# A fused attention and FFN kernel: top-value subtraction moved from VectorE to GpSimd, low halves of the FFN weights made through PSUM, and the order of the work on four engines written anew

## The chip, the cores and the metric

The kernel runs on one core of one Trainium2 chip. The metric is the device time of one execution in microseconds (us), the median of three runs. TensorE (PE) multiplies, VectorE (DVE), ScalarE (ACT) and GpSimd (POOL) do the elementwise work, and SyncE (SP) issues the DMAs. GpSimd has no access to PSUM in this kernel: each of its operands lies in SBUF.

## The reference, cut to what matters

`x` is 2048 tokens by 256 features. There are 16 heads of 16 features, 64 latent keys, the 4 largest logits of 64 per head and token, an FFN of width 688, and FFN weights that are indices into a table of 16 values.

```python
def _L0_attn_ref(hidden_states, Wq, bq, Wk, bk, Wv, bv, Wo, bo, latent_keys):
    Q = (hidden_states @ Wq.T + bq).reshape(b, t, H, HD).transpose(0, 2, 1, 3)
    V = (hidden_states @ Wv.T + bv).reshape(b, t, H, HD).transpose(0, 2, 1, 3)
    latent = latent_keys.reshape(L, H, HD)
    attn_logits = jnp.einsum('bhtd,lhd->bhtl', Q, latent) / math.sqrt(HD)
    topk_logits, topk_idx = jax.lax.top_k(attn_logits, K_TOP)
    attn_weights = jax.nn.softmax(topk_logits, axis=-1)
    ...
    weighted = jnp.einsum('bhtk,bhtkd->bhtd', attn_weights, selected)
    attn_output = (weighted + V).transpose(0, 2, 1, 3).reshape(b, t, d)
    return attn_output @ Wo.T + bo

def _L0_ffn_ref(x, lut, gate_idx, up_idx, down_idx):
    gate = _ghost_linear(x, gate_idx, lut)      # x @ lut[gate_idx].T
    up = _ghost_linear(x, up_idx, lut)
    h = jax.nn.silu(gate) * up
    return _ghost_linear(h, down_idx, lut)

x = x + _layernorm(_L0_attn_ref(_layernorm(x), ...))
x = x + _layernorm(_L0_ffn_ref(_layernorm(x), ...))
```

## The kernel before, in words

The 2048 tokens are worked in G = 8 groups of 256, each of two tiles (t = 0, 1) of 128 tokens. Every engine has a program of its own: a list of calls, written out by hand, to small helpers such as `top(g, t, k)` or `gate_up(g, f)`. An engine runs its list strictly in this order; semaphores tie the engines to each other. So the order of the calls is the schedule, and a call whose input is late holds up all that stands behind it on its engine.

Products that need more than one pass of rounded fp32 (`fp32r`) are split: each operand is kept as a high part (a rounded copy) and a low part (what the rounding left), and `split3` adds three products, high by high, high by low and low by high. A low part is made in two ways. On DVE it is a subtraction, low = value − high, reading the value from PSUM and the high part from SBUF (`low`, `biased_low`, `ffn_weights_lo`). Or `take_off` on PE multiplies the high part by a negative identity (`neg`) and adds it to the value that still stands in the PSUM bank; ACT then copies what is left (`x_rest` and `xT_lo`, `q_rest` and `q_lo`, `attn_rest` and `attn_lo`).

FFN weights. The indices come in NP = 9 pieces of up to 512 columns (`load_indices`, three buffers on SP's queue). For piece i, ACT's `convert(i)` (L789) makes a bf16 copy `rep`, DVE's `one_hot(i, s)`, s = 0 to 3 (L1197), compares it with four table positions each, and PE's `look_up(i, s)` (L444, 12 matmuls) turns the one-hot rows into weights in a PSUM bank. There are two such banks (`bank_of`, GU0 and GU1), used in turn, and the same two are used by `gate_up` later. ACT's `ffn_weights_hi(i)` (L799, L801) writes `fhi`, and DVE's `ffn_weights_lo(i)` (L1217, L1096) subtracts `fhi` from the bank and writes `flo`. `look_up(i + 2, 0)` waits for `flo` of piece i, and `gate_up(0, 0)` for all nine. For the pieces with columns of the down matrix, DVE's `centre_down` (L1206) finds their means.

Attention of a group. POOL normalises (`norm_x`), PE transposes (`turn_x`) and forms `q` and `logits` in the banks LP0 and LP1, ACT copies the logits to `lg[t]`, 16 heads of LROW = 68 columns: 64 logits, and 4 pads of 3e38. DVE's `top(g, t, k)`, k = 0 to 3 (L1144), finds for four heads each the 8 largest, which are the 4 pads and the 4 largest logits. `mark(g, t, k)` (L1153) replaces them by a mark in `marked[t]`, over 68 columns. Each head's largest logit is then taken from the other three and itself by DVE's `shift_top(g, t)` (L1159, 64 columns), and from all 64 logits by POOL's `shift(g, t)` (L1700, 1024 columns). ACT forms the exponentials of both (`top_exps`, `exps`), DVE sums the four and inverts the sum (`sums`, `reciprocals`, L1165, L1169), POOL scales (`scale_exps`, L1707), and DVE's `probs` (L1174) keeps the values where a mark stands. PE transposes them (`turn_probs`), ACT copies them (`probs_turned`), PE multiplies by the latents (`weigh`), adds `v`, and `attn_out` follows.

FFN of a group. After the second normalisation (`add_attn`, L1119, `norm_residual`, `turn_residual`, `rT_hi` on ACT, `rT_lo` on DVE), six chunks f = 0 to 5: PE's `gate_up(g, f)` (up to 12 matmuls, L297 to L299), ACT's `tanh` (L774), DVE's `gate` (L1181) and `hidden` (L1189), ACT's `h_hi` (L690), POOL's `h_lo` (L1714), and PE's `down(g, f)` (6 matmuls). `add_down` and `store` end the group.

So the program has three stretches: the weights are made beside the attention of groups 0 to 2; then attention runs beside the FFN of earlier groups; at the end the FFN of the last groups runs alone.

## Time and profile before

| what | us |
|---|---|
| median of 3 runs | 276.75 |
| lowest, highest run | 276.48, 278.96 |
| the profiled execution | 278.7 |
| its span in the trace | 276.9 |

The profiled execution took 1.8 us more than its span; that is what lies around the span. It lies within the three runs' spread, 1.95 us above their median. Busy shares of the span: PE 83%, DVE 81%, ACT 61%, POOL 56%. The shares are means over the three stretches, so they are to be read stretch by stretch. In a row of a group, "x256 | 51.5, 210" means 256 instructions, 51.5 us busy in all and 210 ns mean of one. Neighbours on an engine overlap a little in the records: one's start comes some 0.08 us before the end of the one ahead.

### The profile page before, as it was taken

To read this page: it belongs to the slowest core of one execution; us is meant where nothing else is said; L and a number is where in the kernel's file an instruction comes from. 1 tells how busy PE (TensorE), PEld (TensorE's weight loads), DVE (VectorE), ACT (ScalarE), POOL (GpSimd) and SP (SyncE) were. 2 spreads that over 40 slices of the span, in tenths; PEclk is the share of its full clock that TensorE was granted. 3 is DMA by queue.
4 is the path that set the end of the run, shared out by engine and by line. 5 is a ranking of instruction groups with operands and counts; after the bars stand their busy time and mean duration, and the time that the engine had idled before them with its cause. 6 is when DMAs were issued, how large, how long until landed. Compare 5 with 4: busy or idle time off the path is not lost.

```text
span 276.9 us, 6188 instructions
## 1 busy us (share of the span) xinstructions
PE 228.5 (83%) x2088; PEld 189.6 (68%) x2088; DVE 224.5 (81%) x1094; ACT 167.7 (61%) x373; POOL 154.4 (56%) x181
## 2 busy tenths in 40 slices
PE   0397663487987799998979999989899999999982
PEld 0163531033643499988878988979798898898981
DVE  4347999999998989989999999889979995336341
ACT  1539663547764576757677876684678385545441
POOL 6130543413547038977786797486677669238351
PEclk9999977559999799999999999999999999999997
DMA  7999998602000000000100000010001000101011
GB/s 167 237 211 274 247 220 185 153 22 57 0 4 2 0 2 2 2 0 0 41 1 2 25 14 2 4 38 2 2 0 40 0 5 0 40 0 38 4 38 38
DMA packets 8100, 14.69 MB, mean 53 GB/s; under 512 B 1283, under 2 KB 7045, under 8 KB 7045
## 3 DMA queue, kind: packets, MB, share of 16 engines
q1 hardware_dynamic: 8068, 14.30, 21.8%
q8 instruction: 16, 0.26, 0.4%
q14 instruction: 16, 0.12, 0.2%
HBM read 12.20 MB, written 2.10 MB: 52 GB/s over the span
## 4 chain that ended last, share of the span: by engine, by line
DVE 34%; PE 30%; POOL 16%; ACT 10%; issue 8%; DMA 1%; POOLq 0%; DVEq 0%; ACTq 0%
DVE marked L1153 10%; DVE m L1144 5%; DVE hot L1197 5%; PE GU L444 4%; POOL pr L1707 4%; DVE e L1159 3%; PE GU L297 3%; PE GU L299 3%; PE GU L298 3%; POOL rn L1682 2%; PE Y L297 2%; POOL hlo L1714 2%; ACT rep L789 2%; PE X L384 2%; ACT squares_r L750 2%
## 5 line engine op out<-in xcount | busy, mean ns | idle before, releaser
L1153 DVE MATCH_REPLACE8 marked<-m,lg 128x68 f32<-128x68 f32 x256 | 51.5, 210 | 0.0
L297 PE MATMUL GU<-rThi,fhi 128*128 128x256 f32 x176 | 50.5, 287 | 1.0 <-DVE gates L1189 1.0
L298 PE MATMUL GU<-rTlo,fhi 128*128 128x256 f32 x176 | 49.5, 281 | 0.0
L299 PE MATMUL GU<-rThi,flo 128*128 128x256 f32 x176 | 49.4, 281 | 0.0
L1714 POOL TENSOR_TENSOR hlo<-gates,hhi 128x256 fp32r<-128x256 f32 (+1 forms) x48 | 36.7, 768 | 22.4 <-ACT hhi L690 22.3
L1700 POOL TENSOR_TENSOR pr<-lg,m 128x1024 f32<-128x1024 f32 x16 | 31.4, 1963 | 28.7 <-DVE m L1144 27.4
L444 PE MATMUL GU<-hot,pick 128*32 128x512 bf16 (+1 forms) x432 | 33.2, 443 | 16.9 <-DVE hot L1197 16.9
L1707 POOL TENSOR_TENSOR pr<-pr,r 128x1024 f32<-128x1024 f32 x16 | 31.2, 1948 | 23.3 <-DVE r L1169 22.8
L1144 DVE MAX8 m<-lg 128x8 f32<-128x68 f32 x256 | 38.0, 214 | 0.4 <-ACT lg L718 0.4
L297 PEld LDWEIGHTS GU<-rThi,fhi 128*128 128x128 f32 x176 | 33.2, 188 | 2.3 <-DVE gates L1189 1.8
L444 PEld LDWEIGHTS GU<-hot,pick 128*32 128x32 bf16 x432 | 11.4, 109 | 33.6 <-DVE hot L1197 17.1
L298 PEld LDWEIGHTS GU<-rTlo,fhi 128*128 128x128 f32 x176 | 33.1, 188 | 0.2
L299 PEld LDWEIGHTS GU<-rThi,flo 128*128 128x128 f32 x176 | 33.2, 188 | 0.0
L1197 DVE TENSOR_SCALAR hot<-rep 128x2048 bf16<-128x2048 bf16 (+1 forms) x36 | 26.8, 750 | 5.3 <-ACT rep L789 5.3
L297 PE MATMUL Y<-fhi,hhi 128*128 128x256 f32 x96 | 29.2, 304 | 2.4 <-POOL hlo L1714 1.5
L690 ACT ACTIVATE hhi<-gates 128x256 fp32r<-128x256 f32 (+1 forms) x48 | 20.0, 417 | 17.0 <-DVE gates L1189 16.8
L1181 DVE SCALAR_TENSOR_TENSOR gates<-gates,GU 128x256 f32<-128x256 f32 (+1 forms) x48 | 19.7, 410 | 12.5 <-ACT gates L774 12.2
L774 ACT ACTIVATE gates<-GU 128x256 f32<-128x256 f32 (+1 forms) x48 | 18.3, 381 | 16.3 <-PE GU L299 16.0
L298 PE MATMUL Y<-flo,hhi 128*128 128x256 f32 x96 | 27.0, 282 | 0.0
L299 PE MATMUL Y<-fhi,hlo 128*128 128x256 f32 x96 | 27.0, 281 | 0.0
L1174 DVE SCALAR_TENSOR_TENSOR pr<-marked,pr 128x1024 f32<-128x1024 f32 x16 | 22.5, 1406 | 2.4 <-POOL pr L1707 2.1
L1189 DVE TENSOR_TENSOR gates<-gates,GU 128x256 f32<-128x256 f32 (+1 forms) x48 | 19.8, 412 | 4.4 <-POOL hlo L1714 3.7
(126 smaller groups left out, 621.8 us busy)
## 6 DMA issues: line engine op xcount, KB each, us to landing
idx<-idx_in SPq DMA_DIRECT2D x32, 256.0 KB, 10.6
out<-idx SPq DMA_DIRECT2D x8, 256.0 KB, 2.1
x<-x_in SPq DMA_DIRECT2D x1, 1024.0 KB, 17.8
x<-x_in SPq DMA_DIRECT2D x2, 256.0 KB, 5.1
x<-x_in SPq DMA_DIRECT2D x1, 512.0 KB, 14.1
idx<-idx_in SPq DMA_DIRECT2D x4, 128.0 KB, 3.0
pT<-wq_in SPq DMA_DIRECT2D x1, 256.0 KB, 6.5
pT<-lb_in SPq DMA_DIRECT2D x1, 256.0 KB, 6.9
```

The costliest lines, as they stand in the source:

```text
L297: pe.matmul(out, lh, rh, start=first, stop=False, skip_group_check=True)
L298: pe.matmul(out, lh, rl, start=False, stop=False, skip_group_check=True)
L299: return pe.matmul(out, ll, rh, start=False, stop=last, skip_group_check=True)
L444: last = pe.matmul(bank_of(i)[b * RB:(b + 1) * RB, 0:w], pick[:, s, p, :], hot[:, s, b, 0:w], start=s == 0 and p == 0, stop=s == STEPS - 1 ...
L690: return act.activation(dst, src, ACT.Copy).then_inc(done, 1)
L1144: last = dve.max(m8[t][:, h, :], lg[t][:, h, :])
L1153: last = dve.match_replace(marked[t][:, h, :], m8[t][:, h, :], lg[t][:, h, :], MARK)
L1174: dve.scalar_tensor_tensor(pr[t][:, :, :], marked[t][:, :, 0:L], MARK, pr[t][:, :, :], ALU.is_equal, ALU.mult).then_inc(s_pr, 1)
L1197: dve.tensor_scalar(hot[:, s, :, 0:w], rep[i % 2][:, :, 0:w], float(NB * s), None, ALU.is_equal)\
L1700: pool.tensor_tensor(pr[t][:, :, :], lg[t][:, :, 0:L], m8[t][:, :, K_TOP:K_TOP + 1].broadcast_to([P, H, L]), ALU.subtract)\
L1707: pool.tensor_tensor(pr[t][:, :, :], pr[t][:, :, :], r4[t][:, :].rearrange("p (h a) -> p h a", a=1).broadcast_to([P, H, L]), ALU.mult)\
L1714: pool.tensor_tensor(hlo[0:rows, f, :], h32[0:rows, f % 2, :], hhi[0:rows, f, :].bitcast(F32), ALU.subtract).then_inc(s_hlo, 1)
```

## The change

1. `shift_top` leaves DVE's program and stands in POOL's, each time ahead of `shift` of the same tile. With it come two waits against overwriting: `top_exps` waits for the sums of the group before, and `reciprocals` for `scale_exps` of the group before.
2. `ffn_weights_lo` leaves DVE. PE's new `weights_rest(i)` takes the high part off in the bank (one matmul of up to 512 columns), and ACT's new `ffn_weights_lo(i)` copies what is left.
3. `marked[t]` has 64 columns instead of 68, and `mark` reads 64. The pads are then no longer among what it searches; the 4 logits still are. `mark(g, t, 0)` now waits for `probs` of the same tile in the group before; for this the one semaphore `s_pr` became one for each tile.
4. The call lists of PE, ACT, DVE and POOL are written in another order. SP's is as before. `stationaries` and `lut_parts` come ahead of the first normalisation, `convert` and `one_hot` of the first three pieces come earlier, and `moments_x(3)` (statistics of groups 4 to 7) comes later.

```diff
-        marked = [sb(f"marked{t}", [P, H, LROW]) for t in range(NT)]
+        marked = [sb(f"marked{t}", [P, H, L]) for t in range(NT)]
...
             def turn_probs(g, t):
-                pe.wait_ge(s_pr, NT * g + t + 1)
+                pe.wait_ge(s_pr[t], g + 1)
...
+            def weights_rest(i):
+                a, w = PIECES[i]
+                if i == 0:
+                    pe.wait_ge(s_neg, 1)
+                if i + 1 == NP:
+                    pe.wait_ge(s_pad, 1)
+                pe.wait_ge(s_fhi, i + 1)
+                take_off(bank_of(i)[:, 0:w], fhi[:, a:a + w], s_fng)
...
             look_up(1, 3)
+            look_up(2, 0)
             q(1)
+            weights_rest(1)
+            q_rest(1)
             v(0)
...
+            def ffn_weights_lo(i):
+                a, w = PIECES[i]
+                cut, blocks = down_blocks(i)
+                rows = P if i + 1 < NP else TAIL
+                act.wait_ge(s_fng, i + 1)
+                if cut:
+                    last = act.activation(flo[:, a:a + cut], bank_of(i)[:, 0:cut], ACT.Copy)
+                for f, lo in blocks:
+                    last = act.activation(flo[0:rows, a + lo:a + lo + D], bank_of(i)[0:rows, lo:lo + D], ACT.Identity,
+                                          bias=nm_d[0:rows, f:f + 1])
+                last.then_inc(s_flo, 1)
...
             def top_exps(g, t):
                 act.wait_ge(s_e4, NT * g + t + 1)
+                after(act, s_s4, NT * (g - 1) + t + 1)
...
                 if k == 0:
                     dve.wait_ge(s_top, NT * g + t + 1)
+                    after(dve, s_pr[t], g)
                 for h in range(4 * k, 4 * k + 4):
-                    last = dve.match_replace(marked[t][:, h, :], m8[t][:, h, :], lg[t][:, h, :], MARK)
+                    last = dve.match_replace(marked[t][:, h, :], m8[t][:, h, :], lg[t][:, h, 0:L], MARK)
...
-            def shift_top(g, t):
-                dve.wait_ge(s_top, NT * g + t + 1)
-                dve.tensor_tensor(e4[t][:, :, :], m8[t][:, :, K_TOP:2 * K_TOP],
-                                  m8[t][:, :, K_TOP:K_TOP + 1].broadcast_to([P, H, K_TOP]), ALU.subtract)\
-                   .then_inc(s_e4, 1)
...
                 dve.wait_ge(s_s4, NT * g + t + 1)
+                after(dve, s_sc, NT * (g - 1) + t + 1)
...
-            def ffn_weights_lo(i):
-                a, w = PIECES[i]
-                cut, blocks = down_blocks(i)
-                rows = P if i + 1 < NP else TAIL
-                dve.wait_ge(s_fhi, i + 1)
...
+            def shift_top(g, t):
+                pool.wait_ge(s_top, NT * g + t + 1)
+                after(pool, s_w4, NT * (g - 1) + t + 1)
+                pool.tensor_tensor(e4[t][:, :, :], m8[t][:, :, K_TOP:2 * K_TOP],
+                                   m8[t][:, :, K_TOP:K_TOP + 1].broadcast_to([P, H, K_TOP]), ALU.subtract)\
+                    .then_inc(s_e4, 1)
```

What stands in a row on the engines, at three places. In these rows `m_0` and `e_0` are `m8` and `e4` of tile 0, and `m_1` is `m8` of tile 1.

DVE before, group 1, tile 0, from the third `top` on (L1144 is `top`, L1197 `one_hot`, L1153 `mark`, L1159 `shift_top`, L1217 `ffn_weights_lo`):

```order
L1144 MAX m_0<-lg 128x8 x4
L1197 TENSOR_SCALAR hot<-rep 128x2048
L1144 MAX m_0<-lg 128x8 x4
L1197 TENSOR_SCALAR hot<-rep 128x2048
L1153 MATCH_REPLACE marked<-m_0,lg 128x68 x4
L1159 TENSOR_TENSOR e_0<-m_0 128x64
L1153 MATCH_REPLACE marked<-m_0,lg 128x68 x4
L1197 TENSOR_SCALAR hot<-rep 128x2048
L1153 MATCH_REPLACE marked<-m_0,lg 128x68 x4
L1217 TENSOR_TENSOR flo<-GU,fhi 128x512
```

DVE now, the same tile, from the third `top` on (L1185 is `top`, L1234 `one_hot`, L1195 `mark`):

```order
L1185 MAX m_0<-lg 128x8 x4
L1234 TENSOR_SCALAR hot<-rep 128x2048
L1185 MAX m_0<-lg 128x8 x4
L1234 TENSOR_SCALAR hot<-rep 128x2048
L1195 MATCH_REPLACE marked<-m_0,lg 128x64 x4
L1234 TENSOR_SCALAR hot<-rep 128x2048
L1195 MATCH_REPLACE marked<-m_0,lg 128x64 x4
L1234 TENSOR_SCALAR hot<-rep 128x2048
L1195 MATCH_REPLACE marked<-m_0,lg 128x64 x4
L1234 TENSOR_SCALAR hot<-rep 128x2048
```

The subtraction and the low half of a piece are gone, and a `one_hot` now stands behind each quarter of `mark`.

POOL before, group 1, tile 0 (L1700 is `shift`, L1707 `scale_exps`, L1673 and L1676 `rstds`):

```order
L1700 TENSOR_TENSOR pr<-lg,m_0 128x1024
L1707 TENSOR_TENSOR pr<-pr,r_0 128x1024
L1673 TENSOR_SCALAR ve_a<-ss_a 128x2
L1676 TENSOR_TENSOR rstd_a<-ve_a,half 128x2
L1673 TENSOR_SCALAR ve_r<-ss_r 128x2
```

POOL now, the same tile (L1706 is `shift_top`, L1699 `shift`, L1713 `scale_exps`, L1672 and L1675 `rstds`):

```order
L1706 TENSOR_TENSOR e_0<-m_0 128x64
L1699 TENSOR_TENSOR pr<-lg,m_0 128x1024
L1672 TENSOR_SCALAR ve_a<-ss_a 128x2
L1675 TENSOR_TENSOR rstd_a<-ve_a,half 128x2
L1713 TENSOR_TENSOR pr<-pr,r_0 128x1024
```

The small subtraction stands ahead of `shift`, and `rstds("a", 0)` has moved ahead of `scale_exps(1, 0)`.

PE before, at the end of `attn_out(1)`, with `q_rest(3)` (L311) and the first matmuls of `gate_up(0, 0)`:

```order
L297 MATMUL X<-whi,ahi 128x256
L298 MATMUL X<-wlo,ahi 128x256
L299 MATMUL X<-whi,alo 128x256
L311 MATMUL LP<-qhi,neg 128x512
L297 MATMUL GU<-rThi,fhi 128x256
L298 MATMUL GU<-rTlo,fhi 128x256
```

PE now, at the end of `q(3)`, with `weights_rest(8)` and `q_rest(3)` (both L312) and the first matmuls of `gate_up(0, 0)`:

```order
L298 MATMUL LP<-xThi,whi 128x256
L299 MATMUL LP<-xTlo,whi 128x256
L300 MATMUL LP<-xThi,wlo 128x256
L312 MATMUL GU<-fhi,neg 128x256
L312 MATMUL LP<-qhi,neg 128x512
L298 MATMUL GU<-rThi,fhi 128x256
L299 MATMUL GU<-rTlo,fhi 128x256
L300 MATMUL GU<-rThi,flo 128x256
```

The last `weights_rest` stands right ahead of `q_rest(3)` and `gate_up(0, 0)`; what PE does ahead of `gate_up(0, 0)` is else the same set of calls as before.

## Rows read from the trace of the kernel before

**Rows 1.** Windows by stage: span, busy us (instructions) per engine, TensorE clock, DMA share, GB/s

```profile
0.00:20.97 20.97, 9.75 (x78) 5.77 (x80) 9.00 (x37) 7.72 (x12) 7.59 (x23) 1.00 0.94 206
20.97:101.30 80.33, 56.77 (x624) 33.13 (x623) 76.05 (x341) 49.56 (x76) 29.75 (x23) 0.85 0.43 100
101.30:229.20 127.90, 121.42 (x1054) 111.96 (x1053) 120.41 (x674) 89.25 (x223) 95.05 (x99) 1.00 0.03 10
229.20:272.00 42.80, 40.57 (x339) 38.79 (x338) 18.20 (x45) 20.87 (x63) 21.08 (x35) 1.00 0.06 19
272.00:277.00 5.00, 0.00 (x0) 0.00 (x0) 0.88 (x2) 0.33 (x2) 0.89 (x2) 0.69 0.16 52
```

**Rows 2.** Page: the span of the profiled execution

```profile
span 276.9 us, 6188 instructions
```

**Rows 3.** Waits of TensorE, 0 to 101.3 us: waiter, releaser, us in total, times, longest

```profile
PE GU L444 <- DVE hot L1197: 16.9, 9, 3.4
```

**Rows 4.** Timeline, DVE and POOL, 48 to 58 us: start, duration, engine, line, operation

```profile
48.78 1.94 POOL L1700 TENSOR_TENSOR pr<-lg,m 128x1024 f32<-128x1024 f32 x1
54.21 1.90 POOL L1707 TENSOR_TENSOR pr<-pr,r 128x1024 f32<-128x1024 f32 x1 [3.50 <-DVE r L1169]
...
49.15 1.65 DVE L1159 TENSOR_TENSOR e<-m 128x64 f32<-128x64 f32 x1
...
54.53 2.13 DVE L1197 TENSOR_SCALAR hot<-rep 128x2048 bf16<-128x2048 bf16 x1
...
57.12 0.67 DVE L1197 TENSOR_SCALAR hot<-rep 128x2048 bf16<-128x2048 bf16 x1
```

**Rows 5.** Groups by form, DVE: line, operation, count, busy us, mean ns, idle before

```profile
L1153 DVE MATCH_REPLACE8 marked<-m,lg 128x68 f32<-128x68 f32 x256 | 51.5, 210 | 0.0
...
L1144 DVE MAX8 m<-lg 128x8 f32<-128x68 f32 x256 | 38.0, 214 | 0.4 <-ACT lg L718 0.4
...
L1119 DVE SCALAR_TENSOR_TENSOR x<-X,rstd_a,x 128x256 f32<-128x256 f32 x16 | 7.0, 478 | 4.8 <-POOL rstd_a L1676 4.8
...
L1217 DVE TENSOR_TENSOR flo<-GU,fhi 128x512 fp32r<-128x512 f32 x5 | 3.4, 673 | 3.8 <-ACT fhi L799 3.8
...
L1096 DVE SCALAR_TENSOR_TENSOR flo<-GU,nm_d,fhi 128x256 fp32r<-128x256 f32 x5 | 2.2, 476 | 0.0
```

**Rows 6.** Groups by form: the nearest rows for what is added on POOL, PE and ACT

```profile
L1700 POOL TENSOR_TENSOR pr<-lg,m 128x1024 f32<-128x1024 f32 x16 | 31.4, 1963 | 28.7 <-DVE m L1144 27.4 <-PE LP L364 1.2
...
L1714 POOL TENSOR_TENSOR hlo<-gates,hhi 128x256 fp32r<-128x256 f32 x40 | 30.9, 776 | 15.4 <-ACT hhi L690 15.4
...
L789 ACT ACTIVATE rep<-idx,nv 128x2048 bf16<-128x2048 int32 x8 | 16.0, 1998 | 6.0 <-DVE hot L1197 6.0
...
L311 PE MATMUL LP<-qhi,neg 128*128 128x512 f32 x8 | 3.2, 405 | 0.0
...
L799 ACT ACTIVATE fhi<-GU 128x512 fp32r<-128x512 f32 x5 | 3.0, 592 | 0.7 <-PE GU L444 0.6
L1673 POOL TENSOR_SCALAR ve_d<-ss_d 128x2 f32<-128x2 f32 x8 | 2.5, 313 | 4.2 <-ACT squares_d L750 4.2
...
L801 ACT ACTIVATE fhi<-GU,nm_d 128x256 fp32r<-128x256 f32 x5 | 2.2, 477 | 2.8 <-DVE nm_d L1209 2.8
```

**Rows 7.** View of line 1159: count, duration ns min/median/max, first and last start

```profile
L1159 DVE TENSOR_TENSOR e<-m x16: 207/834/1647, 28.3 to 221.5; 128x64 f32<-128x64 f32 x16
```

**Rows 8.** Windows of line 1159 alone: stretch, length, busy us (instructions), clock, DMA

```profile
0.00:101.30 101.30, 4.49 (x5) 0.88 0.54 122
101.30:277.00 175.70, 8.26 (x11) 0.99 0.04 13
```

**Rows 9.** Timeline: first `gate_up` matmul; last `probs`; last TensorE matmul

```profile
101.32 0.28 PE L297 MATMUL GU<-rThi,fhi 128*128 128x256 f32 x1
...
227.99 1.23 DVE L1174 SCALAR_TENSOR_TENSOR pr<-marked,pr 128x1024 f32<-128x1024 f32 x1 [0.52 <-POOL pr L1707]
...
271.17 0.28 PE L299 MATMUL Y<-fhi,hlo 128*128 128x256 f32 x1
```

950 lines of the change are left out of this document (475 added, 475 removed).

## The prediction

> **What bounds the kernel now.** I read the windows first, cut where TensorE (PE) changes what it does: 20.97 us (the first low half of a weight piece), 101.3 us (the first `gate_up`), 229.2 us (the last `probs` is done), 272 us (PE is done) [rows 1, 9]. The reader is to compare the busy columns. From 20.97 to 101.3 VectorE (DVE) is busy 76.05 of 80.33 us and PE 56.77: DVE is the bound. The view of waits says the same from PE's side: 16.9 us of PE's idle time there end with a `one_hot` of DVE [rows 3]. From 101.3 to 229.2 both are full, PE 121.42 of 127.9 and DVE 120.41. From 229.2 to 272 PE has 40.57 of 42.8 us and DVE 18.2. So the span is a sum along PE:
>
> 101.3 (start of `gate_up(0, 0)`) + 121.42 + 40.57 (PE's work behind it) + 6.48 + 2.23 (PE idle behind it) + 4.9 (from 272 to the end of the span, 276.9, with no PE) = 276.9 [rows 1, 2].
>
> The lists of PE hold the same calls ahead of `gate_up(0, 0)` before and after the change, but for the nine `weights_rest`. So PE's work behind it stays 162.0 us. Two numbers can change: the start S of `gate_up(0, 0)`, and the idle time I behind it, now 8.7 us.
>
> **Part 1, what DVE loses ahead of S.** Five `shift_top` lie ahead of 101.3 us, 4.49 us [rows 8]. Neighbours overlap by 0.08 us, which leaves 4.1. The low halves: five whole ones 3.4 us, five blocks 2.2 [rows 5], and one of 256 columns and one short block, together about 0.9 by the row of 476 ns; 6.5 in all, less twelve overlaps of 0.08, makes 5.5. Into the same stretch of DVE's list move `add_attn(1)`, two instructions of 478 ns [rows 5], 0.9, and one more quarter of a `top`, four of 214 ns less the overlaps, 0.5. (`moments_x(3)` comes later than before, but still ahead of S, so it counts the same.) Net 4.1 + 5.5 - 0.9 - 0.5 = 8.2 us less.
>
> The marks over 64 columns: DVE takes 673 ns for 512 columns and 478 ns for 256 [rows 5], 0.76 ns a column, so 3 ns for each mark, 0.2 us for the 80 ahead of S and 0.5 behind it. The bounds are nothing and 4/68 of 210 ns, 12 ns each, 1 and 2 us. I take 3 ns, as it comes from the slope.
>
> DVE also stood idle 3.8 us in front of its first low half, because this waited for ACT's `fhi` [rows 5]. That instruction is gone, and `convert(1)` now stands ahead of it in ACT's list. But the next `one_hot` needs `convert(1)`, and this still waits behind `q_hi(0)`. Bounds 0 and 3.8; I take 2.5, as `convert` no longer waits for `q_lo` and `fhi`.
>
> **Part 2, what comes back on DVE.** `shift_top` has 64 columns and lasts between 207 and 1647 ns, median 834 [rows 7]. The timeline shows why: the one at 49.15 us takes 1.65 and ends at 50.80, just behind POOL's `shift`, which ends at 50.72. The `one_hot` at 54.53 takes 2.13 where another takes 0.67, and ends 0.55 behind POOL's `scale_exps` at 56.11 [rows 4]. So these two forms stand still while POOL runs a long instruction with two inputs. The Trainium skill says so too (GPSIMD Engine Reference, Key points): GpSimd shares its SBUF interfaces with VectorE and collides with VectorE instructions that have two SBUF inputs or run in a 2-port mode. By that rule the trace agrees, and it speaks against this change: a wait of this kind moves rather than goes.
>
> In the new order a `one_hot` stands behind the first quarter of `mark`, where before it stood later, behind the `shift_top` that had already waited. In group 1, for tiles 0 and 1, it comes 1.4 us behind the last `top`. POOL is then busy until some 3.0 (one `one_hot` of 0.6 that it lets pass, 0.44 for `shift_top`, 1.96 for `shift` [rows 6]): 1.6 us each. I see one more beside `scale_exps(0, 1)`, about 1.1, and `wv_lo` beside `scale_exps(0, 0)`, 0.6. Together 4.9, against 1.46 (rows 4) and, I guess, one more us of this kind before. I take 2.5 us net. Bounds: nothing, and ten long POOL instructions times 1.46, less the one that was there, 13 us.
>
> **Part 3, what the others gain.** POOL's new `shift_top`: its forms go from 1963 ns at 1024 columns to 776 at 256 [rows 6], so the line gives 0.48 at 64. The bounds are the row of two columns, 0.31, and the row of 256, 0.78 [rows 6]; I take 0.44, near the line. Ahead of S POOL has 29.75 of 80.33 us, so this is hidden by room. What waits for it is `top_exps` and, behind it, `shift`; `top_exps` used to wait for DVE's slow instruction, and now has it earlier; `exps` has it 0.44 later.
>
> ACT gets nine low halves at the price of its high halves, 592 ns whole and 477 a block [rows 6], about 6.1 us; it has 49.56 of 80.33. PE gets nine matmuls at 405 ns [rows 6], 3.6 us, in a stretch with 23.6 us idle. Both are hidden by that room in the sum. What isn't hidden is the last one: `gate_up(0, 0)` waits for `fhi` 8, `weights_rest(8)`, `flo` 8, over PE and ACT in turn, and PE's queue holds `q_rest(3)` and `gate_up(0, 0)` behind this wait. Bounds 0 and 2; I take 1. If the cover goes, each piece costs PE's wait, 0.4 and 0.6 more: nine times 1.0.
>
> S = 101.3 - 8.2 - 0.2 - 2.5 + 2.5 + 1.0 = 93.9.
>
> **Part 4, behind S.** Eleven `shift_top` go from DVE, 8.26 us [rows 8], less overlaps 7.4; with the marks and the 1.4 us moved ahead DVE falls from 120.4 to about 111 of 128 us. No long `one_hot` is left there to take over the wait. POOL rises by 11 times 0.44, from 95.1 to about 100 of 128. PE's idle 8.7 us are many small waits for chains through these engines. The new waits against overwriting look back a whole group, some 16 us (127.9 / 8), and cost nothing unless POOL or DVE is that late. I take 2 us off I, so 6.7. Bounds: 4 (all waits by DVE gone) and 8.7 + 4.8 = 13.5 (POOL's addition in series).
>
> Sum: 93.9 + 162.0 + 6.7 + 4.9 = 267.5 us of span, 9.4 less than 276.9. The profiled execution had 278.7, 1.8 more than its span, so it would have 269.3. It stood 1.95 above the median of 276.75, so the median should be about 267.4, say 267.5.
>
> **The rivals.**
> - *More.* The new neighbours don't meet POOL's long instructions, and I falls to 4: S = 91.4, span 262.3, time 262.1. For it: DVE is full from 20.97 on, so every us off its list counts. Against: rows 4.
> - *POOL takes DVE's place.* POOL runs in order, and chains for `rstds` and `h_lo` now stand behind a longer group. S as forecast and I between 9 and 13.5: 269.7 to 274.2, middle 272. For it: POOL is at 74% behind S before the change. Against: that leaves 33 us of room.
> - *The port takes it all back* (the change doesn't relieve DVE). The 13 us bound of part 2 in place of 2.5: S is 104.4 (or, with half of it, 99.2) with I at 6.7: 272.6 to 277.9, middle 275.5. By the skill's rule above each `one_hot` beside a long POOL instruction pays; the order shows four such places, not ten.
> - *The banks come free late: slower.* `look_up(i + 2, 0)` waits for `flo` of piece i, which now needs PE in turn (held by whatever is ahead in its list) and then ACT, behind a `convert` of 1998 ns [rows 6] or squares. One place: `flo` 2 stands behind `squares_attn(0)`, and `look_up(4, 0)` waits for it, then DVE's `one_hot(5, 0)`. Seven banks are used again; at 2.5 us each (a `convert` and a copy of 592 ns) it is 17.5 us against a gain of 9.4: 285. It decides from 1.3 us a piece. Against: ACT has 30.8 us of room there, and the list puts `convert` two pieces ahead.
>
> **How the numbers follow.** Forecast 0.45 (own range 264.5 to 270.5), more 0.15, POOL 0.20, port 0.12, late banks 0.08. Range 262 to 275: it leaves out the slower case and a part of the port's. A change of 1% is about what the measurement tells from none; 1% lies at 274.0 and 279.5. Faster: 0.15 + 0.45 + 0.16 of POOL's + 0.03 of the port's = 0.79. Slower: 0.07. The rest is 0.14.
>
> **What would show it.** Right: the first `gate_up` matmul at 92 to 96 us; PE behind it busy 162; no PE idle above 8; a `one_hot` of over 1.5 us beside POOL's `shift` in group 1; POOL's 128x64 instruction at 0.3 to 0.8 us. Wrong in part 1 if DVE is less than 90% busy from 21 us to S, and PE's or DVE's waits name ACT's `flo` or `fhi`. Wrong in part 4 if PE waits longer for POOL than before.

## The result, and the profile after

| kernel | median us | runs | lowest, highest |
|---|---|---|---|
| before | 277.86 | 4 | 276.48, 279.15 |
| changed | 261.61 | 4 | 261.38, 261.87 |

The ratio is 0.942, with a 95% interval of 0.936 to 0.948: 5.8% faster. The profiled execution had 261.87 us, 1.8 more than its span. The forecast was 267.5 with a range of 262 to 275, so the sign is right and the gain is 5.9 us larger than forecast: it lies 0.4 us below the range.

The windows of the changed kernel, cut as in [rows 1] where TensorE (PE) changes what it does (17.8 us is the end of the last `one_hot` before VectorE (DVE) waits for ACT; 94.2 the first `gate_up`; 212.3 the end of the last `probs`). After the stretch and its length stand busy us of PE, PE's weight loads, DVE, ACT and POOL, then the clock, the DMA share and GB/s.

```profile
0.00:17.80 17.80, 5.15 (x31) 2.18 (x32) 8.96 (x36) 5.40 (x6) 5.90 (x21) 1.00 0.92 213
17.80:94.20 76.40, 61.27 (x679) 37.61 (x677) 69.14 (x328) 57.10 (x98) 32.90 (x32) 0.93 0.47 112
94.20:212.30 118.10, 117.78 (x1046) 110.69 (x1046) 112.32 (x657) 88.06 (x212) 96.50 (x111) 1.00 0.03 11
212.30:255.10 42.80, 41.73 (x348) 39.90 (x346) 19.12 (x47) 21.95 (x68) 19.78 (x33) 1.00 0.06 19
```

The last stretch, 255.1 to 260.1, has no PE. The third and fourth rows are the news: PE, 121.42 of 127.9 us before, is now busy 117.78 of 118.10, and 41.73 of 42.80 behind that. The three events of [rows 9] in the timeline of the changed kernel (start, duration):

```profile
94.20 0.36 PE L298 MATMUL GU<-rThi,fhi 128*128 128x256 f32 x1
...
210.64 1.67 DVE L1211 SCALAR_TENSOR_TENSOR pr<-marked,pr 128x1024 f32<-128x1024 f32 x1
...
254.35 0.28 PE L300 MATMUL Y<-fhi,hlo 128*128 128x256 f32 x1
```

I call S the start of the first `gate_up` and W the stretch from S to the end of PE's last matmul. Before, S was 101.32 and W 170.13 us (271.45 − 101.32). Now S is 94.20 and W 160.43 (254.63 − 94.20). What lies behind PE's end is 5.45 and 5.47. So of the 16.8 us that the span lost, 7.1 came ahead of S and 9.7 behind it. The forecast had 7.4 ahead of S and 2.0 behind it.

Waits of PE in the changed kernel, ahead of S (waiter, what ended the wait, us in total, times, longest; against [rows 3]), then in W:

```profile
PE LP L305 <- POOL xn L1681: 9.3, 1, 9.3
PE GU L445 <- DVE hot L1234: 8.4, 2, 5.0
...
PE GU L312 <- ACT fhi L833: 1.0, 1, 1.0
...
PE LP L312 <- ACT qhi L725: 0.6, 1, 0.6
PE Y L298 <- DVE idx L1170: 0.5, 2, 0.3
```

and the same view of the kernel before, W alone:

```profile
PE X L304 <- POOL rn L1682: 2.2, 2, 1.8
PE Y L297 <- POOL hlo L1714: 1.5, 2, 1.3
PE GU L297 <- DVE gates L1189: 1.0, 2, 0.5
PE X L311 <- ACT ahi L694: 0.8, 1, 0.8
PE Y L297 <- DVE idx L1129: 0.8, 1, 0.8
...
```

Eight kinds of wait, 7.8 us (three smaller ones are left out here), became two of 1.1. The shares of the chain that ended last say which engines it ran through. Before:

```profile
DVE 34%; PE 30%; POOL 16%; ACT 10%; issue 8%; DMA 1%; POOLq 0%; DVEq 0%; ACTq 0%
```

and changed:

```profile
PE 46%; DVE 33%; ACT 9%; issue 4%; POOL 3%; DMA 2%; SPq 1%; POOLq 0%; DVEq 0%; ACTq 0%
```

POOL has nearly left the chain (16% to 3%) although it has more work than before (29.75 and 95.05 us became 32.90 and 96.50 in stretches of about the same kind).

Groups by form of the changed kernel (against [rows 5, 6]; busy us, mean ns, idle before):

```profile
L1195 DVE MATCH_REPLACE8 marked<-m,lg 128x64 f32<-128x64 f32 x256 | 50.3, 206 | 0.0
...
L1234 DVE TENSOR_SCALAR hot<-rep 128x2048 bf16<-128x2048 bf16 x32 | 25.9, 818 | 10.8 <-ACT rep L821 10.8
...
L1706 POOL TENSOR_TENSOR e<-m 128x64 f32<-128x64 f32 x16 | 6.7, 420 | 25.9 <-DVE m L1185 25.9
...
L717 ACT ACTIVATE flo<-GU 128x512 fp32r<-128x512 f32 x5 | 2.9, 600 | 0.0
...
L312 PE MATMUL GU<-fhi,neg 128*128 128x512 f32 x8 | 3.8, 474 | 1.1 <-ACT fhi L833 1.0
```

POOL's `shift_top` takes 420 ns (forecast 0.44 us), the low half on ACT 600 (592), PE's removal 474 (405). The mark fell from 210 to 206 ns. And the wait beside GpSimd did come back on two `one_hot`, one beside `scale_exps(0, 1)` and one beside `shift(1, 0)`. Timeline of the changed kernel, DVE and POOL (start, duration; against [rows 4]):

```profile
44.05 1.90 POOL L1713 TENSOR_TENSOR pr<-pr,r 128x1024 f32<-128x1024 f32 x1 [0.89 <-DVE r L1206]
54.34 1.93 POOL L1699 TENSOR_TENSOR pr<-lg,m 128x1024 f32<-128x1024 f32 x1
...
44.55 1.95 DVE L1234 TENSOR_SCALAR hot<-rep 128x2048 bf16<-128x2048 bf16 x1
53.56 0.67 DVE L1234 TENSOR_SCALAR hot<-rep 128x2048 bf16<-128x2048 bf16 x1
54.93 1.90 DVE L1234 TENSOR_SCALAR hot<-rep 128x2048 bf16<-128x2048 bf16 x1
```

The two long ones end at 46.50 and 56.83; POOL's instructions beside them end at 45.95 and 56.27. So both end 0.55 us behind POOL's, as in rows 4; the one at 53.56, with POOL's long instruction not yet begun, takes 0.67.

### The profile page after: what moved, and what is told of

Same layout as the page of the kernel before. It is cut to its first block, busy times and chain, and to the rows that moved or that the text cites. A ratio compares the mean times of both kernels' runs of the same rounds, so it can differ in the third digit from the quotient of the medians.

```text
span 260.1 us, 6264 instructions
## 1 busy us (share of the span) xinstructions
PE 225.9 (87%) x2097; PEld 190.4 (73%) x2097; DVE 210.4 (81%) x1066; ACT 172.9 (66%) x385; POOL 156.0 (60%) x197
## 4 chain that ended last, share of the span: by engine, by line
PE 46%; DVE 33%; ACT 9%; issue 4%; POOL 3%; DMA 2%; SPq 1%; POOLq 0%; DVEq 0%; ACTq 0%
DVE marked L1195 9%; DVE m L1185 5%; PE GU L298 5%; PE GU L299 5%; PE GU L300 5%; PE Y L298 4%; DVE pr L1211 4%; PE GU L445 4%; PE Y L299 3%; PE Y L300 3%; PE LP L365 3%; ACT rep L821 3%; DVE hot L1234 3%; PE LP L356 2%; DMA idx<-idx_in 2%
## 5 line engine op out<-in xcount | busy, mean ns | idle before, releaser
L1195 DVE MATCH_REPLACE8 marked<-m,lg 128x64 f32<-128x64 f32 x256 | 50.3, 206 | 0.0
L1720 POOL TENSOR_TENSOR hlo<-gates,hhi 128x256 fp32r<-128x256 f32 (+1 forms) x48 | 36.1, 755 | 20.1 <-ACT hhi L709 19.9
L1713 POOL TENSOR_TENSOR pr<-pr,r 128x1024 f32<-128x1024 f32 x16 | 31.1, 1947 | 13.9 <-DVE r L1206 11.1
L1185 DVE MAX8 m<-lg 128x8 f32<-128x68 f32 x256 | 37.5, 212 | 1.8 <-ACT lg L749 1.8
L1234 DVE TENSOR_SCALAR hot<-rep 128x2048 bf16<-128x2048 bf16 (+1 forms) x36 | 27.6, 772 | 10.8 <-ACT rep L821 10.8
L445 PE MATMUL GU<-hot,pick 128*32 128x512 bf16 (+1 forms) x432 | 28.6, 396 | 8.4 <-DVE hot L1234 8.4
L1699 POOL TENSOR_TENSOR pr<-lg,m 128x1024 f32<-128x1024 f32 x16 | 31.0, 1935 | 0.6 <-PE LP L365 0.5
L298 PE MATMUL Y<-fhi,hhi 128*128 128x256 f32 x96 | 28.5, 297 | 0.6 <-DVE idx L1170 0.5
L806 ACT ACTIVATE gates<-GU 128x256 f32<-128x256 f32 (+1 forms) x48 | 18.2, 378 | 13.7 <-PE GU L300 13.4
L445 PEld LDWEIGHTS GU<-hot,pick 128*32 128x32 bf16 x432 | 9.8, 99 | 20.3 <-issue 7.5
L1211 DVE SCALAR_TENSOR_TENSOR pr<-marked,pr 128x1024 f32<-128x1024 f32 x16 | 23.8, 1490 | 0.7 <-POOL pr L1713 0.2
L749 ACT ACTIVATE lg<-LP 128x1024 f32<-128x1024 f32 x16 | 16.3, 1024 | 10.6 <-issue 5.3
```

What stands on the lines that cost most here:

```text
L298: pe.matmul(out, lh, rh, start=first, stop=False, skip_group_check=True)
L445: last = pe.matmul(bank_of(i)[b * RB:(b + 1) * RB, 0:w], pick[:, s, p, :], hot[:, s, b, 0:w], start=s == 0 and p == 0, stop=s == STEPS - 1 ...
L1185: last = dve.max(m8[t][:, h, :], lg[t][:, h, :])
L1195: last = dve.match_replace(marked[t][:, h, :], m8[t][:, h, :], lg[t][:, h, 0:L], MARK)
L1211: dve.scalar_tensor_tensor(pr[t][:, :, :], marked[t][:, :, :], MARK, pr[t][:, :, :], ALU.is_equal, ALU.mult).then_inc(s_pr[t], 1)
L1234: dve.tensor_scalar(hot[:, s, :, 0:w], rep[i % 2][:, :, 0:w], float(NB * s), None, ALU.is_equal)\
```

## The experiments

The questions were: which of the four parts gave the 16.8 us, and why W fell by 9.7 and not by 2. Each kernel ran beside the kernel before on one chip, but not all on the same one, so medians of different kernels are best compared by their ratios. The ratio is to the kernel before, with its 95% interval. S, W and the span are those of each kernel's one profiled execution.

| kernel | median us | ratio | span | S | W |
|---|---|---|---|---|---|
| before | 277.7 to 278.9 | 1 | 276.9 | 101.32 | 170.13 |
| changed | 261.61 | 0.942 [0.936, 0.948] | 260.1 | 94.20 | 160.43 |
| edits_only | 275.24 | 0.990 [0.986, 0.993] | 273.5 | 101.25 | 166.82 |
| b_shift_pool | 272.08 | 0.979 [0.974, 0.983] | 270.0 | 97.87 | 166.66 |
| order_only2 | 273.05 | 0.978 [0.972, 0.984] | 271.4 | 97.34 | 168.65 |
| a_flo_dve | 265.06 | 0.955 [0.950, 0.960] | 263.2 | 96.54 | 161.20 |
| a_shift_dve_late | 268.83 | 0.966 [0.961, 0.970] | 266.8 | 95.31 | 165.97 |
| a_shift_dve_first | 268.90 | 0.966 [0.961, 0.971] | 266.2 | 95.14 | 165.54 |
| front_new_back_old | 267.11 | 0.959 [0.955, 0.963] | 265.4 | 93.69 | 166.22 |
| front_old_back_new | 270.24 | 0.970 [0.966, 0.975] | 268.1 | 100.07 | 162.57 |
| conv1_early | 260.06 | 0.935 [0.930, 0.940] | 257.7 | 91.80 | 160.42 |
| port_avoid | 263.61 | 0.947 [0.941, 0.952] | 262.4 | 96.41 | 160.48 |
| fewer_tops | 260.26 | 0.934 [0.930, 0.937] | 259.1 | 94.45 | 159.16 |
| marks_68 | 262.42 | 0.942 [0.939, 0.945] | 260.6 | 94.51 | 160.64 |

W is the firmer column: TensorE's granted clock is 1.00 there in every one of these traces. S is less firm. Ahead of it the clock falls to its lower level, 1.2 GHz in place of 2.4, for a while, and not equally long in each execution: the kernel before spanned 274.9 to 275.4 us in the executions with a mean granted clock of 0.964 or 0.965, and 276.5 to 277.5 in all but one of those with 0.951 to 0.960 (that one had 274.8). Its trace is one with 0.951. So differences in S of 1 to 2 us between two traces can come with the clock.

**edits_only: the edits in the old order.** The kernel before with all three edits, each call in the old lists. Each `shift_top` stands ahead of `shift` on POOL, and the nine low halves leave DVE. Their calls on PE and ACT I placed by hand: on ACT behind `logits(0, 0)`, `q_hi(1)`, `exps(0, 1)`, `probs_turned(0, 1)`, `exps(1, 0)`, `logits(2, 0)`, `probs_turned(1, 1)`, `attn_hi(1)` and `q_hi(3)`. The pattern, for one piece and one tile, on PE, ACT, DVE and POOL:

```diff
             q(1)
+            weights_rest(1)
...
             q_hi(1)
+            ffn_weights_lo(1)
...
-            ffn_weights_lo(1)
...
-            shift_top(0, 1)
...
+            shift_top(0, 1)
             shift(0, 1)
```

> The old call lists with all three edits: shift_top on GpSimd ahead of shift, low halves over PSUM and ScalarE (calls put in by hand one or two look-ups later), marks over 64 columns. Theory 'load': most of the gain is here, 264 to 269. Rival 'order': the old lists can't use the relief, 271 to 276, and TensorE's idle time behind gate_up(0, 0) stays above 6 us.

Measured 275.24: 1% faster, and S at 101.25, not moved at all, though DVE had 6.5 us less to do ahead of it (78.52 busy, 85.07 before). DVE's waits there say where this went:

```profile
DVE hot L1233 <- ACT rep L821: 9.7, 2, 5.6
DVE s L1200 <- ACT w L759: 6.9, 3, 3.6
```

The first was 5.3 us before, beside 3.8 in front of the low half [rows 5], which is gone from DVE: 9.7 against 9.1. The second was 1.2, and this is where the 6.5 us went. ACT's timeline of this kernel shows one such wait being made. POOL's `e` was done at 61.25 us; `w`, which reads it, starts at 68.58:

```profile
61.98 0.60 ACT L717 ACTIVATE flo<-GU 128x512 fp32r<-128x512 f32 x1 [2.10 <-PE GU L312]
...
67.62 0.61 ACT L717 ACTIVATE flo<-GU 128x512 fp32r<-128x512 f32 x1
...
68.58 0.29 ACT L759 ACTIVATE w<-e 128x64 f32<-128x64 f32 x1
```

ACT stood 2.10 us for PE in one low half and ran a second ahead of `w`, so that `w` started 7.3 us behind the end of `e`. In b_shift_pool (below), the same order without low halves on ACT, it started 4.3 us behind it (67.56 against 63.24). That is the chain that my rival of the late banks feared, met through `w` rather than the banks, at my own hand-placed calls.

**a_flo_dve: the low halves back on DVE in the new order.** `weights_rest` leaves PE, `ffn_weights_lo` leaves ACT and stands on DVE, at places again chosen by hand; the first two:

```diff
             one_hot(1, 3)
+            ffn_weights_lo(0)
...
             mark(0, 0, 3)
+            ffn_weights_lo(1)
```

> The new kernel with the low halves of the FFN weights made by VectorE again (nine calls put in by hand where ScalarE's high half is just done); all else as in the new one. Theory 'load': 5.5 us of VectorE's list ahead of gate_up(0, 0) come back, so its start moves from 94.2 to 98 to 100 and the time to 266 to 268. Rival: the list has slack in waits for ScalarE's copies of the indices, 262 to 264.

Measured 265.06, between what the two theories gave and 3.4 us above the changed kernel; S 2.3 later (DVE busy 81.79 ahead of it, not 78.11) and W 0.8 longer. So in the new order the route through PSUM is worth some 3 us; by the two spans in the old order (270.0 without it, 273.5 with it, marks over 64 columns in the second alone) it lost 3.5 where I placed it.

**order_only2: the new order alone.** The changed kernel with none of the three edits: low halves on DVE as above, `shift_top` on DVE, marks over 68 columns. In eight of the 16 tiles `shift_top` stands behind the tile's first `mark`. In the other eight the new order has `sums` ahead of the first `mark`, and `sums` needs what `shift_top` makes; there it stands earlier, behind the call that follows the last `top`.

For one tile, on DVE and then on POOL:

```diff
             mark(1, 0, 0)
+            shift_top(1, 0)
...
-            shift_top(1, 0)
             shift(1, 0)
```

> The new call lists alone: shift_top back on VectorE (behind the first quarter of mark, or behind the call that follows the last top where mark comes too late), the low halves of the weights made by VectorE, marks over 68 columns. The old lists with all edits had 275.2 us (gate_up(0, 0) at 101.25 us), the old kernel 277.7, the new one 261.6. Theory 'order' (the new lists make most of the gain): 266 to 270. Theory 'both are needed' (the lists were made for the lighter VectorE): 271 to 277.

Measured 273.05, as the theory that both are needed had it. The order alone gives 2.2%; W fell only by 1.5. Shares of its chain:

```profile
DVE 58%; PE 18%; ACT 8%; issue 7%; POOL 4%; DMA 3%; SPq 1%; POOLq 0%; DVEq 0%; ACTq 0%
```

In the new order POOL is off the chain (4%), and DVE is most of it.

**b_shift_pool: `shift_top` alone, in the old order.** The kernel before with the POOL part of edits_only, and nothing else.

> The old kernel with shift_top moved to GpSimd ahead of shift, nothing else; the old lists. All three edits in the old lists had 275.2, the old kernel 277.7 to 278.9, with gate_up(0, 0) at 101.25 in both and TensorE needing 166.8 and 170.1 us behind it. Expected if shift_top makes this gain behind the start: 274.5 to 276.5. If the low halves or marks do: 277 to 279.

Measured 272.08, more gain than either guess, and half of it in S. With a_flo_dve this closes a table of order and place, low halves on DVE in all four (the changed order's right-hand kernel has marks over 64 columns too):

| span (S, W) | `shift_top` on DVE | on POOL |
|---|---|---|
| old order | 276.9 (101.3, 170.1) | 270.0 (97.9, 166.7) |
| new order | 271.4 (97.3, 168.7) | 263.2 (96.5, 161.2) |

In the span the two nearly add up: 6.9 and 5.5, together 13.7. Stretch by stretch they don't. Ahead of S each alone gives 3.5 and 4.0, together 4.8. In W each alone gives 3.5 and 1.5, together 8.9. Marks over 64 columns can't be what makes the difference in W: marks_68 puts them at 0.2 us there.

**a_shift_dve_late and a_shift_dve_first: `shift_top` back on DVE in the new order**, as in order_only2 but all else as changed. Late: behind the first `mark`. First: right behind the last `top`, where `shift`, which waits for the same `top`, is only about to start. For late the same holds as for order_only2: in half of the tiles it stands ahead of the first `mark`.

> The new kernel with shift_top back on VectorE, mostly behind the first quarter of mark, where it meets GpSimd's shift; all else as in the new one. If VectorE's load behind gate_up(0, 0) still counts: 268 to 271 and TensorE idle behind gate_up(0, 0) back at 6 us or more. If the new order leaves room on VectorE there: 262 to 266.

> The new kernel with shift_top back on VectorE, but right behind the last quarter of top, ahead of everything else, so that it starts before GpSimd's shift can. With it behind the first mark (a_shift_dve_late) the time was 268.8 against 261.6, gate_up(0, 0) started at 95.3 and TensorE needed 166.0 us behind it (new kernel 94.2 and 160.4). Theory 'port' (the price of shift_top on VectorE is the wait beside GpSimd's long instruction, not its work): the instruction lasts 0.2 to 0.3 us and the time is 261.5 to 264. Rival 'load or place' (any instruction there costs): 266 or more.

The view of the subtraction (duration ns, least, median, most), late and then first:

```profile
L1201 DVE TENSOR_TENSOR e<-m x16: 206/1022/2407, 28.0 to 206.8; 128x64 f32<-128x64 f32 x16
```

```profile
L1201 DVE TENSOR_TENSOR e<-m x16: 224/226/1961, 26.5 to 204.7; 128x64 f32<-128x64 f32 x16
```

The median fell from 1022 to 226 ns, the sum from 14.6 to 8.2 us. The medians of time are 268.83 and 268.90: no gain, and theory 'port' falls. Of the 6.4 us saved 3.5 went into `one_hot`, whose 32 whole ones took 24.4 us late and 27.9 first, and 1.6 into `probs` (20.1 and 21.7). DVE's whole busy time up to PE's end fell by 0.4 us only (217.4 to 217.0). Here the waits beside POOL that were taken from one instruction of DVE were met by others. Being on DVE at all costs 7.2 us against the changed kernel: 6.7 and 6.1 us of span, of which 5.5 and 5.1 lie in W. PE is idle 5.2 and 4.8 us there, less than the 6 I had expected for late.

**front_new_back_old and front_old_back_new: which half of the order.** All edits; the calls up to the first `gate_up` in the one order and the calls behind it in the other.

The cut is `gate_up(0, 0)` on PE, `gate(0, 0)` on DVE, `tanh(0, 0)` on ACT and `h_lo(0, 0)` on POOL. The first lines behind the cut on PE, the new order with − and the old with +:

```diff
             gate_up(0, 0)
+            gate_up(0, 1)
             logits(3, 0)
-            gate_up(0, 1)
+            gate_up(0, 2)
             logits(3, 1)
+            down(0, 0)
+            gate_up(0, 3)
             turn_probs(2, 0)
             turn_residual(1)
-            gate_up(0, 2)
...
```

> All edits; on each engine the new list up to the first gate_up, gate, tanh and h_lo call, and from there what is left in the old order. Theory 'the order behind gate_up(0, 0) cut TensorE's idle time': start at 94 as in the new kernel and idle behind it 6 us or more, 267 to 271. Rival 'the lighter VectorE did': idle stays under 3, 261 to 264.

> All edits; on each engine the old list up to the first gate_up, gate, tanh and h_lo call, and from there what is left in the new order. Theory 'the order behind gate_up(0, 0) cut TensorE's idle time': start at 101 and idle behind it under 3 us, 267 to 270. Rival: start at 101 and idle at 6 or more, 273 to 276.

The new calls behind S give 5.5 to 5.8 us (267.11 to 261.61; W 166.22 to 160.43), and the new calls ahead of S 8.6 (270.24 to 261.61), of which 5.9 in S and 2.1 in W. PE's idle time in W is 5.6 us with the old calls behind S and 2.6 with the new ones. The chains name the engine. Shares with the old calls behind S, then with the new:

```profile
PE 32%; POOL 22%; DVE 18%; ACT 15%; issue 7%; DMA 3%; SPq 1%; POOLq 0%; DVEq 0%; ACTq 0%
```

```profile
PE 42%; DVE 22%; ACT 8%; issue 6%; POOL 1%; POOLq 0%; DVEq 0%; ACTq 0%
```

With edits_only and the changed kernel there are four kernels that differ in the two halves alone. With the old calls behind S POOL's share is 15% (edits_only) and 22%, with the new 1% and 3% (changed), whichever calls stand ahead. So it is the order behind S that takes POOL out of the chain.

**conv1_early: one call on ACT.** Part 1 counted on DVE's early idle time to shrink; it had grown, from 9.1 (3.8 in front of the low half [rows 5] and 5.3 in front of `one_hot`) to 10.8 us. ACT's timeline of the changed kernel shows why: `q_hi(0)`, itself 3.47 us late, stands ahead of `convert(1)`.

```profile
20.03 0.84 ACT L725 ACTIVATE qhi<-LP,bqv 128x256 fp32r<-128x256 f32 x2 [3.47 <-PE LP L300]
20.76 2.00 ACT L821 ACTIVATE rep<-idx,nv 128x2048 bf16<-128x2048 int32 x1
```

```diff
             xT_lo(0)
-            q_hi(0)
             convert(1)
+            q_hi(0)
             q_lo(0)
```

> The new kernel with ScalarE's convert(1) ahead of q_hi(0), where ScalarE idles 3.5 us. In the new kernel VectorE stands idle from 17.8 to 22.8 us for this copy. Theory 'VectorE's list sets the start of gate_up(0, 0)': the one_hots of piece 1 start 3 to 4 us earlier, gate_up(0, 0) at 91 to 92.5 and the time 258 to 260. Rival 'the start is set by the attention chain of group 0 and its logits': no change, 261 to 262.

```profile
16.61 2.00 ACT L821 ACTIVATE rep<-idx,nv 128x2048 bf16<-128x2048 int32 x1 [0.20 <-DMA idx<-idx_in]
18.73 0.84 ACT L725 ACTIVATE qhi<-LP,bqv 128x256 fp32r<-128x256 f32 x2
```

`convert(1)` starts 4.1 us earlier, DVE's waits for it fell from 10.8 to 6.7 us, but its wait for the first logits grew from 0.4 to 2.2. That leaves 2.3, and S fell by 2.4. The median is 260.06, the lowest of all; the intervals of its ratio and of the changed kernel's (0.930 to 0.940, 0.936 to 0.948) still overlap. W is 160.42, the changed kernel's 160.43.

**port_avoid: the two long `one_hot` moved.** If those two waits cost 1.3 us each, moving them behind a `mark`, which doesn't wait, should give them back.

```diff
             mark(0, 1, 2)
-            one_hot(2, 1)
             mark(0, 1, 3)
+            one_hot(2, 1)
...
             mark(1, 0, 0)
-            one_hot(4, 0)
             mark(1, 0, 1)
-            one_hot(4, 1)
             mark(1, 0, 2)
-            one_hot(4, 2)
+            one_hot(4, 0)
+            one_hot(4, 1)
             mark(1, 0, 3)
+            one_hot(4, 2)
```

> The new kernel with VectorE's marks and one_hots in two places swapped, so that the one_hots of 1.90 and 1.95 us no longer stand beside GpSimd's long instructions (one_hot(2, 1) behind mark(0, 1, 3), one_hot(4, 0) behind mark(1, 0, 2)). Theory 'the waits beside GpSimd cost span': both one_hots at 0.7 us, gate_up(0, 0) 1 to 2.5 us earlier, 259.5 to 260.8. Rival 'they are hidden in other waits': 261.3 to 262.

Neither was what came. `one_hot(2, 1)` started 0.2 us earlier and still ended 0.55 behind POOL's instruction, at 1.18 us in place of 1.95; only `one_hot(4, 0)` was free of its wait. DVE's busy time ahead of S fell by 1.4 us (78.11 to 76.73), and S came 2.2 us later. DVE's waits ahead of S, of which those for PE and for `w` are new and that for `rstd_a` was 0.2:

```profile
DVE hot L1234 <- PE GU L445: 2.5, 3, 2.1
...
DVE x L1160 <- POOL rstd_a L1675: 1.5, 1, 1.5
DVE s L1201 <- ACT w L759: 1.1, 1, 1.1
```

The wait of 2.1 us for PE stands in front of `one_hot(3, 3)`, ahead of the second of the two places. The timelines of this kernel show how PE came to be late:

```profile
44.39 1.18 DVE L1234 TENSOR_SCALAR hot<-rep 128x2048 bf16<-128x2048 bf16 x1
```

```profile
45.00 3.54 POOL L1681 TENSOR_SCALAR xn<-x,nm,rstd_x 128x256 f32<-128x256 f32 x2
```

```profile
48.59 1.11 PE L305 MATMUL LP<-ident,xn 128*128 128x128 f32 x4 [1.50 <-POOL xn L1681]
...
51.04 1.97 PE L365 MATMUL LP<-ident,pr 128*128 128x128 f32 x8
```

PE had its first `one_hot` 0.9 us earlier than in the changed kernel (`look_up(2, 1)` at 45.62, not 46.55). Then POOL's two `xn`, beside `one_hot(2, 2)` and `probs` that now run without a pause, took 3.54 us in place of 1.53, and PE's turn of them came 0.6 later. And TensorE's granted clock stood at 1.2 GHz in place of 2.4 from 44.1 to 54.3 us here, in the changed kernel only from 43.5 to 50.3: the eight transposes took 1.97 us against 1.09, the 36 matmuls behind them 2.80 against 2.13. By the end of this PE was 2.2 us behind, which is all that S lost. Read so, 1.6 of the 2.2 us came with the clock and 0.6 with POOL's `xn`. The other executions agree that not all of the loss is the clock's: two of this kernel with a mean clock of 0.978 spanned 261.2 and 261.3 us, the changed kernel's with 0.977 to 0.979 spanned 259.8 to 260.1. No run separates the two places.

**fewer_tops: is W the floor of PE?** Three kernels had W at 160.42 to 160.48 with different S. This one leaves three of four `top` and `mark` instructions out in groups 3 to 7.

```diff
-                for h in range(4 * k, 4 * k + 4):
+                for h in range(4 * k, 4 * k + (4 if g < 3 else 1)):
```

> The changed kernel with one edit: in groups 3 to 7 top and mark work on one head of each four, so 3 of 4 MAX8 and 3 of 4 MATCH_REPLACE of these ten tiles are left out, 240 instructions of some 0.21 us, about 50 us of VectorE's work, nearly all of it behind the first gate_up. The four heads' results in between keep what an earlier group left; this part of the computation is missing. It asks whether the 160.4 us from the first gate_up to TensorE's last matmul, which three kernels share, is what TensorE itself needs. Theory floor (TensorE bounds that stretch, VectorE no longer does): the stretch stays at 159.5 to 160.4 us, the span at 259 to 260.5, the median at 260.5 to 262. Rival (VectorE, busy 112 of 118 us there, still holds TensorE up within that stretch, in waits that the modelled ends of the matmuls hide): the stretch falls to 152 to 157 us, the median to 253 to 258.

Windows, W alone, of the kernel before, the new order alone, the changed kernel, and this one:

```profile
101.32:271.45 170.13, 161.97 (x1391) 150.75 (x1389) 138.59 (x717) 109.59 (x283) 116.13 (x133) 1.00 0.04 12
```

```profile
97.34:265.99 168.65, 162.14 (x1390) 150.88 (x1390) 141.07 (x719) 108.69 (x277) 114.36 (x132) 1.00 0.04 12
```

```profile
94.20:254.63 160.43, 159.51 (x1391) 150.59 (x1390) 131.44 (x702) 109.57 (x277) 116.28 (x144) 1.00 0.04 13
```

```profile
94.45:253.61 159.16, 158.70 (x1391) 150.42 (x1390) 97.59 (x342) 108.74 (x277) 117.19 (x144) 1.00 0.04 13
```

DVE lost 33.9 us of work there (I had said nearly 50) and W 1.3. So in the changed kernel DVE holds this stretch up by no more than 1.3 us. That TensorE is the bound is read from its own rows: weight loads busy 150.42 of 159.16 us, and two waits, 0.9 us in all. ACT (108.74) and POOL (117.19) were not relieved in any run; that they hold nothing up here is argued from their room. W came out 0.3 us below what theory 'floor' gave and 2.2 above the upper end of the rival's. The PE busy column is worth a look: 161.97, 162.14, 159.51 and 158.70 us for the same 1390 or 1391 matmuls.

**marks_68: marks over 68 columns.**

```diff
-                    last = dve.match_replace(marked[t][:, h, :], m8[t][:, h, :], lg[t][:, h, 0:L], MARK)
+                    last = dve.match_replace(marked[t][:, h, :], m8[t][:, h, :], lg[t][:, h, :], MARK)
```

> The changed kernel with one edit: marks over 68 columns as in the kernel before, 64 in no place. The slope of VectorE's instructions gave 3 ns for each mark, 0.2 us ahead of the first gate_up (80 marks) and 0.5 behind it. Theory slope: a MATCH_REPLACE of 68 columns is 3 ns longer than one of 64 (below 6), the start of gate_up 0.2 to 0.4 us later, the stretch behind it as long as before because TensorE bounds it; median 261.7 to 262.1, no difference that five rounds can tell. Rival (the marks cost by columns, 4 of 68): 12 ns each, start 1 us later, median 262.5 to 263.5.

The view of the mark over 68 columns in this kernel, and over 64 in the changed one:

```profile
L1195 DVE MATCH_REPLACE8 marked<-m,lg x256: 200/219/253, 28.0 to 210.9; 128x68 f32<-128x68 f32 x128
```

```profile
L1195 DVE MATCH_REPLACE8 marked<-m,lg x256: 195/207/221, 28.5 to 210.3; 128x64 f32<-128x64 f32 x128
```

The shortest are 5 ns apart, near my 3, the medians 12, the rival's figure; S moved by 0.3 us. The ratio, 0.9419 against 0.9416, is no difference, though all five runs (261.91 to 262.71) lie above the changed kernel's four (261.38 to 261.87). In b_shift_pool and order_only2 the 68-column mark took 211 and 209 ns on average. What a mark costs stays open between 3 and 15 ns; what it did to the time is below what these runs tell.

## Why the prediction was right and wrong

**The start S: right in sum (93.9 forecast, 94.20 measured), by two errors that cancel.** Ahead of S, DVE was busy 85.07 us and idle 16.25 before, 78.11 and 16.09 after. So its busy time fell by 7.0, and its idle time by 0.2. I had forecast 5.9 of busy time (8.2 + 0.2 − 2.5) and 2.5 of idle time less, 1.0 of which the end would take back. The 1.1 us of busy time that came extra and the 1.3 us of idle time that did not come (0.2 against 1.5) nearly cancel: the sum is luck.

- *The 2.5 us of idle time* failed at the condition I had named myself: `convert(1)` waits behind `q_hi(0)`. I took a value between the bounds 0 and 3.8 and did not ask when `q_hi(0)` would come; it came 2.6 us later than before (20.03 against 17.44). PE's wait for the first normalised tile had grown from 7.0 to 9.3 us. I read this as the price of `stationaries` and `lut_parts`, which now stand ahead of the first normalisation; no run moved them. conv1_early shows that the term was there for the taking: 2.4 us in S.
- *The 1.1 us of busy time:* 0.9 of it is a term I had wrong. I charged S with `add_attn(1)`, since it stands ahead of `gate(0, 0)` in DVE's new list. But S is PE's `gate_up(0, 0)`, which does not wait for it, and `add_attn(1)` started at 94.62, behind S.
- *What comes back beside GpSimd, 2.5 us:* right in size. Ahead of S the 32 `one_hot` took 25.9 us for 25.2 before, `wlo` 2.1 for 1.4, `nm_d` 0.9 more, `ve_x` 0.4 more: 2.7. The four places were right too: beside `scale_exps(0, 1)` 1.3 us (1.95 − 0.67; forecast 1.1), beside the two `shift` of group 1 1.2 and 1.5 (1.6 each), and `wlo` 0.7 (0.6). But port_avoid shows that moving a call away from such a place can make POOL wait in its turn.
- *The 1.0 us at the end:* PE's wait in front of `q_rest(3)` was 0.6 us, for `q_hi(3)`, and none is seen for the last `fhi` or `flo`.
- *The three costs counted as hidden* (over the whole kernel POOL 6.7 us, ACT 6.0, PE 4.2) were hidden in this order, and only in it. In edits_only the same work on ACT held `w` back and kept S where it was. My sentence "hidden by that room in the sum" named a mean of an engine's room. The order decides whether the room is where the work comes.

**W: the step that failed is Part 4, "I take 2 us off I", with the bound of 4 below it.** Forecast were 162.0 of PE's work and 6.7 idle; measured 159.5 and 0.9. Even with the bound of 4 the sum gave 262.1, the low end of my range. Two things are in it.

First, the term "PE's work behind it stays 162.0 us" was mis-sized by 2.5. The matmuls are the same, and weight loads are busy 150.75 and 150.59 us. So the busy column of matmuls held some waiting. The Trainium skill has the warning (Perfetto Trace Analysis, Identifying the Most-Contended Engine): matmul busy share is not a good measure, because pipelined instructions look smaller in the trace, and MFU and the busy share of the weight loads are to be read instead. The four windows above agree that it is a poor measure, though here the column was too large and not too small: the loads stay within 0.5 us, the matmuls' column moves by 3.4. The loads fill 89% of W before and 94% after. With that row I could have seen that as much as 19 us of W was no weight load, rather than 8 us idle.

Second, the idle time went to nearly zero, which I had excluded by taking half of it as fixed. No row stood behind the 4. With the three smaller kinds counted, PE's waits in W before that name DVE were 2.4 us (all of them gone would have left 6.3 of the 8.7), those that name POOL 3.7 and ACT 1.7. Of these 7.8 us 1.1 are left. The table of four shows why my two parts were each small and the whole large. Moving `shift_top` alone gave 3.5 us in W, the new order alone 1.5, both 8.9. The shares of the chains are in step with that: in the old order POOL holds 16% of it (15% with `shift_top` moved), and taking work from DVE cannot shorten what waits for POOL's `rn` and `hlo`, the first two of PE's waits. In the new order POOL is down to 4%, DVE has 58%, and now what DVE loses comes off the time, until PE is the bound. That the one bound hid the other is read from chains and from these four traces. The split orders bear it out for POOL. Which of the many moved calls does it was not tried.

I had no term for the order behind S at all. Yet front_new_back_old puts 5.5 us of the time on exactly that.

**The rivals.** *More* had the right side: 262.1 us forecast, 261.61 measured. But it got there with S at 91.4 and an idle time of 4, neither of which came (94.2 and 0.9), so its number is luck. *POOL takes DVE's place* fell: PE waited for POOL 3.7 us in W before, and not at all after. *The port takes it all back* fell: 2.7 us came, not 13. *Late banks* did not occur in the changed kernel, where PE waited for an `fhi` once, 1.0 us at 81.75, and not in the last piece, for which I had forecast it; its chain through ACT is what edits_only met.

**The signs.** S, the long `one_hot` and POOL's small instruction came as named for *right*. Of those for *wrong*, DVE was 94% busy from 21 us to S (69.14 of 73.20), and the wait for `fhi` did appear, 1.0 us. PE's 162 us did not hold, and no sign that I named would have shown an idle time below 4.

**A rule that spoke against the change.** Waits beside GpSimd are real here, on both engines: the 1.90 us `one_hot` above, a 64-column subtraction on DVE at up to 2407 ns, and POOL's two `xn` at 3.54 us in place of 1.53 (port_avoid). The Trainium skill goes on (Perfetto Trace Analysis, Optimizing Scalar/DVE Operations) to say that moving operations between GpSimd and VectorE might not help, as they share a port. Here it helped: b_shift_pool moves that one call and saves 6.9 us of span in the old order. On DVE it ran right beside POOL's `shift` and paid for it; on POOL it stands ahead of `shift` in the same queue, at a mean of 420 ns in the changed kernel.

## What to carry to other kernels

- Before you call an idle time fixed, ask what PE's floor is, and look at the weight loads beside the matmuls' busy column; many small waits on several engines may all go at once, as 7.8 us of them became 1.1 here. The weight loads alone are not the floor either: they filled 94% of W when little else was left. Where two engines hold the chain in turn, each single repair looks small, so a sum of single effects is too low.
- Work that fits into an engine's room on average is free only if no call that others wait for stands behind it. Read this from the order and from arrival times: here the same nine copies gained 3 us in one order and lost 3.5 in another.
- A wait beside another engine's long instruction is not a cost by its length. Twice a kernel here moved a call out of its way, and gained nothing or lost time, as the next instruction or the other engine waited instead.
- Before you explain a difference of 1 or 2 us ahead of S, lay the granted clock of the two traces side by side.
